# Cross-attention layer: three-term head stacks on two halves of the partitions, and row maxima split ahead of their transposition

## The diff under test

A head's stack has three terms (rounded times rounded, and the two mixed ones). The heads of a pair no longer stand side by side along the free dimension with 128 rows each, but one on partitions 0 to 63 and one on 64 to 127; rows 48 and 49 of a half take the maxima. Score products contract over 50 rows of one half; the maximum product of the same unit now takes the pair's other head, so it contracts over 48 rows of the other half. Each half is filled by its own transfers (12 for a group, of half the size, in place of eight). The negated maxima are rounded and the rest is taken while they are still 128 x 16, both are transposed in one go, and one copy takes the result out of PSUM; two transfers in place of one put it into the stacks. The feed-forward stage's buffers are named anew, with one more buffer. The helpers cut here change accordingly.

```diff
-TERMS = 4
-REST = TERMS * D
-MROW = P - 2
+TERMS = 3
+HALF = P // 2
+MROW = TERMS * D
...
+    def column(j, c):
+        return (j % CT * PAIR + j // CT) * KC + c
...
-        stacks = sb("stacks", [P, NG, 2, PAIR, CT, T], F32R)
+        stacks = sb("stacks", [P, NG, 2, PAIR, T], F32R)
...
                     for i in range(PAIR):
                         rows = slice((g * PAIR + i) * D, (g * PAIR + i + 1) * D)
-                        for kp in range(2):
-                            for qp in range(2):
-                                to = (2 * kp + qp) * D
-                                sp.dma_start(stacks[to:to + D, g, :, i, :, :].bitcast(F32),
-                                             parts[rows, kp:qp + 3:qp + 2 - kp, :, :].bitcast(F32)
+                        for t in range(CT):
+                            for term, (kp, qp) in enumerate(((0, 0), (0, 1), (1, 0))):
+                                to = t * HALF + term * D
+                                sp.dma_start(stacks[to:to + D, g, :, i, :].bitcast(F32),
+                                             parts[rows, kp:qp + 3:qp + 2 - kp, t, :].bitcast(F32)
                                              ).then_inc(stacked[PAIR * g + i], DMA)
...
-                    act.dma_start(stacks[MROW:MROW + 2, g, 1, :, :, :].bitcast(F32),
-                                 m_both[:, :].bitcast(F32)).then_inc(m_placed[g], DMA)
+                    for part in range(2):
+                        act.dma_start(stacks[MROW + part:P:HALF, g, 1, :, :].bitcast(F32),
+                                     m_both[part * HG * KC:(part + 1) * HG * KC, :].bitcast(F32)
+                                     ).then_inc(m_placed[g], DMA)
...
-                    dve.tensor_copy(neg_max[:, g % 2, 1, :], neg_max[:, g % 2, 0, :]).then_inc(mx_twice, 1)
...
-                    dve.tensor_copy(m_hi[:, :], xc_ps[0:2 * HG * KC, 0:P]).then_inc(mhi_done, 1)
...
-                    dve.scalar_tensor_tensor(m_both[:, :], m_hi[:, :].bitcast(F32), lo_rows[:, 0:1],
-                                             xc_ps[0:2 * HG * KC, 0:P], ALU.mult, ALU.add
-                                             ).then_inc(mlo_done, 1)
+                    dve.tensor_copy(max_parts[:, g % 2, 0, :], neg_max[:, g % 2, :]).then_inc(mx_hi, 1)
+                    dve.wait_ge(mx_hi, b * NG + g + 1)
+                    dve.tensor_tensor(max_parts[:, g % 2, 1, :], neg_max[:, g % 2, :],
+                                      max_parts[:, g % 2, 0, :].bitcast(F32), ALU.subtract
+                                      ).then_inc(mx_lo, 1)
...
+                    dve.tensor_copy(m_both[:, :], xc_ps[0:2 * HG * KC, 0:P]).then_inc(mlo_done, 1)
...
                                 if j == 2:
-                                    max_hi(*m)
-                                if j == 3:
-                                    split_max(*m)
+                                    take_max(*m)
...
-                    k_rows, q_rows = (stacks[0:MROW, g, n, j // CT, j % CT, :] for n in (0, 1))
+                    rows = slice((j ^ 1) % CT * HALF, (j ^ 1) % CT * HALF + MROW)
+                    k_rows, q_rows = (stacks[rows, g, n, j // CT, :] for n in (0, 1))
...
-                    k_rows, q_rows = (stacks[:, g, n, j // CT, j % CT, :] for n in (0, 1))
+                    rows = slice(j % CT * HALF, j % CT * HALF + MROW + 2)
+                    k_rows, q_rows = (stacks[rows, g, n, j // CT, :] for n in (0, 1))
```

More of the change, by code:

```diff
@@ L50, in xattn_kernel @@
     LEAD = KC + 2
-    STACK = TERMS * DMA
+    STACK = TERMS * CT * DMA
     SCALE = float(D) ** -0.5
@@ L95, in xattn_kernel @@
         lo = {"k": parts[:, 1], "q": parts[:, 3]}
-        stacks = sb("stacks", [P, NG, 2, PAIR, CT, T], F32R)
+        stacks = sb("stacks", [P, NG, 2, PAIR, T], F32R)
+        act_lo_1 = sb("act_lo_1", [P, FT, T], F32R)
         v_ones = sb("v_ones", [P, KC, H, 2 * D])
         probs = sb("probs", [P, 2, HG, T])
-        neg_max = sb("neg_max", [P, 2, 2, HG * KC])
-        m_hi = sb("m_hi", [2 * HG * KC, P], F32R)
+        neg_max = sb("neg_max", [P, 2, HG * KC])
+        max_parts = sb("max_parts", [P, 2, 2, HG * KC], F32R)
         m_both = sb("m_both", [2 * HG * KC, P], F32R)
-        lo_rows = sb("lo_rows", [2 * HG * KC, 1])
         pv_sb = sb("pv_sb", [P, 2, T])
@@ L150, in xattn_kernel @@
         mx_done = sem("mx_done")
-        mx_twice = sem("mx_twice")
+        mx_hi = sem("mx_hi")
+        mx_lo = sem("mx_lo")
         mt_made = sem("mt_made")
-        mhi_done = sem("mhi_done")
         mlo_done = sem("mlo_done")
@@ L202, in xattn_kernel @@
         h_full, act_full = ln["k"], probs[:, 0]
-        h_hi, h_lo = stacks[:, 0, 0, 0], stacks[:, 0, 1, 0]
-        act_hi = [stacks[:, 1 + i, 0].rearrange("p i t n -> p (i t) n") for i in range(2)]
-        act_lo = [stacks[:, 1 + i, 1].rearrange("p i t n -> p (i t) n") for i in range(2)]
+        h_hi, h_lo = stacks[:, 0, 0], stacks[:, 0, 1]
+        act_hi = [stacks[:, 1 + i].rearrange("p k i n -> p (k i) n") for i in range(2)]
+        act_lo = [stacks[:, 3].rearrange("p k i n -> p (k i) n"), act_lo_1[:, :, :]]
         up_ps, down_ps = sc_ps + mx_ps, [pv_ps, xc_ps]
@@ L261, in fill_stack @@
                         wait_apart(sp, sc_made, unit_of(b, (g + 1) * KC, 0) - UNITS)
+                    else:
+                        sp.wait_ge(cleared, CT)
                     for i in range(PAIR):
                         rows = slice((g * PAIR + i) * D, (g * PAIR + i + 1) * D)
-                        for kp in range(2):
-                            for qp in range(2):
-                                to = (2 * kp + qp) * D
-                                sp.dma_start(stacks[to:to + D, g, :, i, :, :].bitcast(F32),
-                                             parts[rows, kp:qp + 3:qp + 2 - kp, :, :].bitcast(F32)
+                        for t in range(CT):
[3 more added lines that the diff above has]
+                                             parts[rows, kp:qp + 3:qp + 2 - kp, t, :].bitcast(F32)
                                              ).then_inc(stacked[PAIR * g + i], DMA)
@@ L448, in _ @@
                 pool.wait_ge(consts, 3)
-                pool.memset(lo_rows[:, :], -1.0).then_inc(consts, 1)
+                pool.memset(v_ones[:, :, :, D:2 * D], 1.0).then_inc(consts, 1)
                 pool.wait_ge(consts, 4)
[L451 to L457, removed]
+                for t in range(CT):
+                    ones = slice(t * HALF + HALF // 2, (t + 1) * HALF)
+                    pool.memset(stacks[ones, :, 0].bitcast(F32), 1.0).then_inc(cleared, 1)
                 pool.wait_ge(cleared, 2)
@@ L463, in _ @@
                         ln_rest(0, n, t)
-                pool.wait_ge(rest_done["q"], 2)
-                pool.memset(stacks[REST:P, 2:NG, 0].bitcast(F32), 1.0).then_inc(cleared, 1)
-                pool.wait_ge(cleared, 3)
                 add_pos(1, "k")
                 add_pos(1, "q")
-                pool.wait_ge(pos_added["q"], 2)
-                pool.memset(stacks[REST:P, 1:NG, 1].bitcast(F32), 0.0).then_inc(cleared, 1)
-                pool.wait_ge(cleared, 4)
                 tokens(1)
@@ L772, in row_max @@
                     if c == 0 and j == 0 and not (first and g < 2):
-                        dve.wait_ge(mt_made, b * NG + g - 1)
[L774 to L780, removed]
-                    dve.tensor_copy(neg_max[:, g % 2, 1, :], neg_max[:, g % 2, 0, :]).then_inc(mx_twice, 1)
@@ L783, in max_hi @@
-                def max_hi(b, g):
-                    dve.wait_ge(mt_made, b * NG + g + 1)
-                    if not (isinstance(b, int) and b == 0 and g == 0):
-                        dve.wait_ge(mlo_done, b * NG + g)
-                    dve.tensor_copy(m_hi[:, :], xc_ps[0:2 * HG * KC, 0:P]).then_inc(mhi_done, 1)
[L790 to L796, removed]
-                    dve.scalar_tensor_tensor(m_both[:, :], m_hi[:, :].bitcast(F32), lo_rows[:, 0:1],
-                                             xc_ps[0:2 * HG * KC, 0:P], ALU.mult, ALU.add
-                                             ).then_inc(mlo_done, 1)
+                        dve.wait_ge(mx_lo, b * NG + g - 1)
@@ new lines, in row_max, with split_max @@
+                    source = (mx_ps + sc_ps)[j] if fresh else mx_ps[j % 2]
+                    dve.tensor_reduce(neg_max[:, g % 2, column(j ^ 1, c):column(j ^ 1, c) + 1], source[:, :],
+                                      AX_X, ALU.max, negate=True).then_inc(mx_done, 1)
+                def split_max(b, g, first=False):
+                    dve.wait_ge(mx_done, unit_of(b, (g + 1) * KC, 0))
+                    if not (first and g < 2):
+                        dve.wait_ge(mt_made, b * NG + g - 1)
+                    dve.tensor_copy(max_parts[:, g % 2, 0, :], neg_max[:, g % 2, :]).then_inc(mx_hi, 1)
[3 more added lines that the diff above has]
+                                      ).then_inc(mx_lo, 1)
@@ L802, in invert_sums, with take_max @@
```

(26 more changed lines are left out.)

## The program it belongs to

```python
q  = layer_norm(transpose(x + pos), ln_q_g, ln_q_b)
kv = layer_norm(transpose(ctx_2048 + pos), ln_kv_g, ln_kv_b)
Q, K, V = split(q @ Wq), split(kv @ Wk), split(kv @ Wv)      # 16 heads of 16
attn = einsum('bhqd,bhkd->bhqk', Q, K) / sqrt(16)
ctx  = einsum('bhqk,bhkd->bhqd', softmax(attn), V)
r    = merge(ctx) @ Wo + q
h    = layer_norm(r, ffn_ln_g, ffn_ln_b)
out  = transpose(gelu(h @ W1 + b1) @ W2 + b2 + r)
```

## Where the time went without the edit

| what | before |
|---|---|
| median of 3 runs (lowest to highest) | 1397.03 us (1389.73 to 1404.26) |
| profiled execution: time, span | 1408.47 us, 1406.6 us |
| TensorE busy (weight loads) | 1304.9 us, 93% (794.6 us, 56%) |
| VectorE, ScalarE, GpSimd busy | 71%, 64%, 27% |
| row maxima, 1012 reductions | 656.8 us, 683 ns each |
| exponentials, 1024 | 589.6 us, 601 ns each |
| stack transfers, 512 of 128 KB | 4.7 us from issue to landing |
| mean granted TensorE clock | 0.975 of full speed |

### Its profile

One profiled execution on the slowest core, in us unless ns is written; L12 is line 12 of the kernel. 1 busy time (PEld: TensorE's weight loads), 2 busy tenths in 40 slices (PEclk: granted clock), 3 DMA queues, 4 the chain that ended last, 5 costly groups with the idle time before them and its releaser, 6 DMA issues.

```text
span 1406.6 us, 25182 instructions
## 1 busy us (share of the span) xinstructions
PE 1304.9 (93%) x6656; PEld 794.6 (56%) x6656; DVE 997.4 (71%) x2010; ACT 903.2 (64%) x1670; POOL 376.7 (27%) x316
## 2 busy tenths in 40 slices
PE   5599998999898998999999999999998998899998
PEld 4355554555555554546465555555555444688887
DVE  3677776887676777778777877778686664666664
ACT  4176666675666666667676757676766567567664
POOL 7322222222222232323232323232221003222221
PEclk9699999999999999999999999999999999999999
DMA  4928583858484848484858584858484852222221
GB/s 114 138 52 142 115 144 91 150 110 151 104 144 100 150 88 147 107 149 108 150 115 154 108 158 96 158 112 156 104 151 83 153 127 85 76 90 75 75 89 60
DMA packets 80272, 164.54 MB, mean 117 GB/s; under 512 B 18801, under 2 KB 22385, under 8 KB 80241
## 3 DMA queue, kind: packets, MB, share of 16 engines
q1 hardware_dynamic: 75072, 162.06, 57.7%
q10 hardware_dynamic: 5168, 2.11, 0.6%
HBM read 45.10 MB, written 34.08 MB: 56 GB/s over the span
## 4 chain that ended last, share of the span: by engine, by line
PE 71%; DMA 14%; SPq 5%; issue 3%; DVE 3%; ACT 2%; ACTq 1%; POOL 0%; DVEq 0%; POOLq 0%
PE sc_ps L1090 16%; PE pv_ps L1101 14%; PE mx_ps L1077 13%; DMA stacks<-m_both 10%; SPq L267 4%; DMA stacks<-parts 3%; PE t_ps L1021 3%; PE xc_ps L1047 3%; PE t_ps L1002 2%; PE pv_ps L1157 2%; PE sc_ps L1136 2%; PE xc_ps L1157 2%; PE mx_ps L1136 2%; PE xc_ps L1198 2%; PE t_ps L1026 2%
## 5 line engine op out<-in xcount | busy, mean ns | idle before, releaser
L775 DVE TENSOR_REDUCE neg_max<-mx_ps 128x1 f32<-128x512 f32 x1012 | 656.8, 683 | 284.1 <-PE mx_ps L1077 281.5
L584 ACT ACTIVATE probs<-sc_ps 128x512 f32<-128x512 f32 x1024 | 589.6, 601 | 403.7 <-PE sc_ps L1090 400.2
L1090 PE MATMUL sc_ps<-stacks 128*128 128x512 f32 x1024 | 452.5, 443 | 53.9 <-DMA stacks<-m_both 49.8
L1077 PE MATMUL mx_ps<-stacks 126*128 126x512 f32 x1012 | 418.3, 414 | 15.5 <-DMA stacks<-parts 13.8
L1090 PEld LDWEIGHTS sc_ps<-stacks 128*128 128x128 f32 x1024 | 196.3, 192 | 271.5 <-ACT probs L584 154.9
L1101 PE MATMUL pv_ps<-probs,v_ones 128*32 128x512 f32 x2048 | 278.8, 617 | 0.9 <-ACT probs L584 0.9
L1077 PEld LDWEIGHTS mx_ps<-stacks 126*128 126x128 f32 x1012 | 195.6, 193 | 67.7 <-DVE neg_max L775 26.9
L433 POOL TENSOR_TENSOR ctx_parts<-ctx_raw,ctx_parts 128x512 fp32r<-128x512 f32 x32 | 41.5, 1297 | 407.9 <-ACT ctx_parts L562 407.9
L1101 PEld LDWEIGHTS pv_ps<-probs,v_ones 128*32 128x32 f32 x2048 | 40.6, 108 | 89.0 <-issue 64.8
L425 POOL TENSOR_TENSOR ln_parts_k<-ln_k,ln_parts_k 128x512 fp32r<-128x512 f32 x32 | 41.6, 1301 | 150.0 <-ACT ln_parts_k L558 150.0
L418 POOL TENSOR_SCALAR tok_k<-tok_k,mv_k,rstd_k 128x256 f32<-128x256 f32 x60 | 73.0, 1227 | 2.7 <-POOL rstd_k L412 2.7
(11 more groups left out here) (116 smaller groups left out, 1580.0 us busy)
## 6 DMA issues: line engine op xcount, KB each, us to landing
stacks<-parts SPq DMA_DIRECT2D x512, 128.0 KB, 4.7
ctx_scratch<-pv_sb SPq DMA_DIRECT2D x64, 256.0 KB, 4.9
kv_in<-in_ctx_dram SPq DMA_DIRECT2D x16, 512.0 KB, 6.4
x_in<-in_x_dram SPq DMA_DIRECT2D x16, 512.0 KB, 7.2
q_mid<-ln_q SPq DMA_DIRECT2D x16, 512.0 KB, 2.9
q_res<-q_mid SPq DMA_DIRECT2D x16, 512.0 KB, 4.9
ctx_raw<-ctx_scratch SPq DMA_DIRECT2D x32, 256.0 KB
inv_sum<-inv_scratch SPq DMA_DIRECT2D x32, 256.0 KB
```

Source lines behind the costliest of these rows:

```text
L584: act.activation(probs[:, s % 2, j, :], sc_ps[j % 2][:, :], ACT.Exp, scale=SCALE).then_inc(exp_done, 1)
L775: dve.tensor_reduce(neg_max[:, g % 2, 0, j * KC + c:j * KC + c + 1], source[:, :], AX_X, ALU.max, negate=True).then_inc(mx_done, 1)
L1077: pe.matmul(target[:, :], q_rows[:, c * P:(c + 1) * P], k_rows, start=True, stop=True).then_inc(mx_made, 1)
L1090: pe.matmul(sc_ps[j % 2][:, :], k_rows[:, c * P:(c + 1) * P], q_rows, start=True, stop=True).then_inc(sc_made, 1)
```

## Timing with the edit

The kernel now needs 6.4% more time.

The kernel after takes 1484.26 us (median of 4 runs, 1475.96 to 1493.05), the kernel before beside it 1393.74 us (median of 4): the ratio is 1.0638, 95% interval 1.0545 to 1.0731. It is 6.4% slower. Ratios in this document leave out runs in a slow state, over 1.5% above the fastest of the same kernel, and so are not the quotients of the medians.

A forecast was written before the change was run, and what follows sets the result against it. TensorE was taken as the attention stage's bound, busy 66.73 of 69 us a batch. Saving 15, less 3 to 5, with imperfect overlap and late maxima, gave 63; six us times 15.5 batches off 1397 gave 1,300 us, range 1,235 to 1,380.

The forecast's parts named there:

- Some 0.7 us for each of four groups: Attention stage, maxima's transfer: two issues of 0.63 us, shorter hiding steps and an earlier copy add this to a batch.
- The stack's transfers move a quarter less, in 12 issues in place of eight; that about balances.: Attention stage, stack transfers: fewer bytes against more issues, taken to cost or save about nothing.
- 64 units a batch times 0.24 us would save 15 us: Attention stage, TensorE: score and maximum products on different array halves overlap, saving 0.24 us a unit, 15 us a batch.
- 3 to 5 us for the changes of shape: Attention stage, TensorE: most steps get two more changes of shape, 0.2 to 0.3 us together, 3 to 5 a batch.
- TensorE and VectorE level: Attention stage: TensorE's busy time comes to 55 to 57 us a batch, level with VectorE, whose work hardly changes.
- the 63 us of the sum: Attention stage, one batch: about 60 us for two engines not fully overlapping, plus 0.7 us for each of four groups.
- The strongest way to the other side: Halves don't overlap; added shape changes (50 us) and second issues (40 us) remain: about 1,450 us; chance of slower 0.08.

## Looking back

### Why the prediction was wrong

**The cause.** A group's row maxima, 16 KB, reach the stacks late, TensorE stands for them twice in each batch, for group 1 and for group 2, and behind nearly each stand its clock halves. The waits for this transfer grew from 41.4 to 104.6 us, and the time at half clock from 72 to 302 us. When the maxima went in one transfer again (all on one half, so that the other half's heads went without theirs) and the fetch of 1 MB of inputs was held until group 1's had landed, the kernel took 1374.43 us in place of 1484.26, 1.5% below the kernel before (ratio 0.9851, 0.9797 to 0.9906). Of the 0.0787 between the ratios, 0.0292 came with the one transfer and 0.0495 with the hold. The shares depend on that order: with both issues kept, and the fetch and a second bulk transfer, ahead of group 2's maxima, held back, the ratio fell by 0.0649, to 0.9989. So what the bulk transfers ahead of the maxima cost is the larger part either way.

**"Some 0.7 us for each of four groups" for the maxima.** This is the step that failed. The direction was right, but the sum took the second issue by its 0.63 us on ScalarE's queue, and nothing but the shorter steps beside it: 2.8 us a batch. Measured, a batch took 76.1 us, and 68.6 us with one transfer and the fetch held, so that mending the late maxima gave back 7.5 us a batch. Group 2's last packet came 5.44 us after the first issue in place of 3.33, and with one issue put back 3.32. In one batch its 36 packets came in two bunches, 18 from 2.73 to 2.97 us and 18 from 4.84 to 5.17 us behind the first issue, though the issues were 0.55 us apart: each of the two transfers waited for itself. It takes the bulk traffic as well: with two issues kept and the bulk transfer ahead of group 2's maxima held back, they landed after 1.98 us. The Trainium skill, DMA: Bandwidth & Descriptors, section on queues, rings and completion order, says that each DMA engine takes turns between the queues, a whole packet of descriptors at a time. The two bunches are no contradiction to it, and no run here shows the turns themselves. The same split made in the kernel before, with nothing else changed in the program, brought 1506.96 us, a ratio of 1.0825; there the transfers also went out in smaller pieces, 64 packets a group in place of 34, so that the count of issues alone isn't shown to be the reason.

**"The stack's transfers move a quarter less, in 12 issues in place of eight; that about balances."** This was the second failed step, since it looked only at the queue's own length, and its price is the larger one. Beside the lighter transfers a store landed in 2.4 us in place of 5.1 (from its issue to that of the load that needs it), so the queue reached the fetch of a later batch's inputs 2.3 us sooner: 0.9 us ahead of group 1's maxima, where it had been 1.6 us behind. Group 1 then landed after 6.56 us in place of 3.46, and after 2.79 us with the fetch held behind it (and one issue). The second issue isn't what delays group 1: in two batches of the kernel after without the fetch ahead its maxima landed after 1.98 and 2.31 us, in two issues. A transfer off the critical path had become faster, and what it let start collided with one that is on it.

**The clock was left out of the sum.** A stand of 3 us on TensorE costs more than 3 us. From 674 to 676 us it did nothing, and from 678 us on the granted clock was 0.50 for about 3 us; a score product took 0.79 us there and 0.49 us at 2.4 GHz. Behind the wait for group 1 the next step took 5.79 us in place of 4.65. Where a wait went, so did the fall of the clock behind it: with the bulk transfers held ahead of both groups it fell in the middle batches, but for one time, only behind a new wait, that for the next batch's stack. But it stays low for longer than before: with one transfer and the fetch held the waits for the maxima came to 40.8 us, as before the change (41.4), and the half clock to 163 us against 72. Why, and what that costs, no run shows.

**"64 units a batch times 0.24 us would save 15 us", less 3 to 5 us for the changes of shape, and TensorE and VectorE level.** The mechanism was right: where nothing holds them, the two products start within 0.01 us of each other and run beside each other. The size of the saving was not, in medians at the full clock. First, a set of four products ahead of the probability-value group takes 0.67 us when nothing waits and 1.02 us before; that is 0.35 us and not the 0.47 us of two products hidden. Second, the set behind the probability-value group went from 1.05 to 1.01 us only, because it waits for ScalarE; with ScalarE taking only half of the exponentials it took 0.67 us. So 16 steps save some 6 us a batch by these two numbers, an estimate, in place of 15. The changes of shape were priced about right: each group of other products between two sets now takes longer: six value products 0.90 us in place of 0.71, six projections 1.60 in place of 1.40, eight transposes 1.02 in place of 0.79 to 0.85, one transpose of maxima 0.21 in place of 0.04. At 18 such groups a batch and 0.2 us each that makes an estimated 3.6 us, within the 3 to 5. A step with a value projection then gains 0.35 + 0.04 - 0.19 = 0.2 us of 4.5. The Trainium skill, TensorEngine Tiling (Array Packing), section Key Properties, says that a change of the tiling mode drains the engine; the 0.17 to 0.23 us more of a group that stands between half-array sets agree.

So even without the late maxima of group 1 and the second issue a batch took 68.6 us, not the 63 us of the sum, against 71.0 us before: 2.4 us less, about the 6 less 3.6 us above. The forecast of 1,300 us would have missed by 74 us on a kernel that had both repaired.

**The strongest way to the other side** was given as halves that don't overlap, at 1,450 us. The time came out there and beyond, but by another way: the halves overlap, and the transfers ahead of them are late.

### What to carry to other kernels

When a change makes bulk transfers lighter, ask what the queue behind them then starts earlier, and whether a small transfer that an engine waits for is issued just then; a wait that orders the fetch behind it can be worth more than the change itself (69 us here). Before such a transfer is split in two, ask what stands ahead of it: under bulk traffic here each part waited for itself, and the price was not the issue time. Price a stand of TensorE with the half clock behind it, and a saving on TensorE by the sets that nothing else holds.

### What the runs showed of the hardware

- By the trace's records, two products on different halves of the array started together even where the program has a product of the first one's half between them: where nothing held them, the starts of four products were two and two, 0.34 us apart, in either order of the program.
- Behind waits of like size the half clock lasted longer in the kernels with half-array products. With two issues in the kernel before, the steps ahead of groups 1 and 2 held 6.2 us a batch of idle TensorE and 8.6 us a batch were at half clock; in the kernel after with one issue it was 5.1 us of such waiting and 16.1 us. Why was not tried.
- A transfer of 16 KB landed 1.71 to 1.75 us after its issue where a fetch of 1 MB came 2.2 us or more behind it, 3.30 to 5.44 us where the fetch came 1.0 to 1.8 us behind it, and 5.89 to 6.83 us (in two issues) where it came 0.7 to 1.0 us ahead.
